# Pairwise order and 64-row halves in the first two groups of an attention layer on one core

## The edit

In the first two groups each round is worked off unit by unit: the scores of unit u, then the first 64-row halves of its masks, the first halves of the transposes of unit u-2, the second halves of the masks and, after a wait for the first halves, the second halves of the transposes. The two heads of a unit use opposite halves of the rows, and swap. A transposing half has 64 moving columns. The transposition of the factor stands in the second unit's step. ScalarE copies one more odd head per tile of these groups and lays two masks instead of four, those of unit 2. VectorE's order follows, the third group's loops are rewritten without being reordered, and the order of the bank uses is adapted.

```diff
--- before.py
+++ after.py
@@ -51,8 +51,8 @@
 SW = D + 2 * H
 ND = NU // 2
 NB = 7
-ODD_ON_ACT = ((2,), (1, 2), ())
-OVER_MASK = (((3, 1), (1, 1), (2, 0), (2, 1)), ((3, 1), (1, 1), (2, 0), (2, 1)), ((2, 0), (2, 1), (3, 1), (0, 0), (1, 0)))
+ODD_ON_ACT = ((0, 2), (0, 1, 2), ())
+OVER_MASK = (((2, 0), (2, 1)), ((2, 0), (2, 1)), ((2, 0), (2, 1), (3, 1), (0, 0), (1, 0)))
 FIN = ((0, 8), (8, 2))
 
 
@@ -92,13 +92,23 @@
     if d % 2:
         order = ((1, 0), (0, 0), (0, 1), (1, 1))
     else:
-        order = ((0, 0), (0, 1), (1, 1)) if late else ((1, 1), (0, 0), (0, 1))
+        order = ((0, 0), (0, 1), (1, 1)) if late else ((0, 1), (0, 0))
     return [(2 * d + 2 + i, hh) for i, hh in order if d + 1 < ND and laid(2 * d + 2 + i, hh)]
 
 
 def four(d):
 
     return [(2 * d + i // 2, i % 2) for i in range(4)]
+
+
+def paired(d):
+
+    return d < 4 * NT
+
+
+def half(j, n):
+
+    return slice(64 * j, min(64 * j + 64, n))
 
 
 def emptied(k):
@@ -145,6 +155,18 @@
 USES = []
 for _d in range(ND + 4):
     _w, _q = _d // 2, _d % 2
+    if paired(_d):
+        USES += [("s", 2 * _d, 0), ("s", 2 * _d, 1)]
+        if _d:
+            USES += [("t", 2 * _d - 2, 0), ("t", 2 * _d - 2, 1)]
+        USES += [("s", 2 * _d + 1, 0), ("s", 2 * _d + 1, 1)]
+        if _q == 1 and NT <= _w - 1:
+            USES += [("f", _w - 1)]
+        if _q == 1 and _w + 1 == 2 * NT:
+            USES += [("l", _w + 1)]
+        if _d:
+            USES += [("t", 2 * _d - 1, 0), ("t", 2 * _d - 1, 1)]
+        continue
     if _d < ND:
         USES += [("s",) + x for x in four(_d)]
     if _q == 0 and 2 * NT <= _w - 2 < NW - 1:
@@ -417,6 +439,8 @@
         s_nm = sem("shift_ready")
         s_exp = sem("exp_ready")
         s_t = sem("probs_transposed")
+        s_th = sem("first_halves_transposed")
+        s_mh = sem("first_halves_masked")
         s_pv = sem("values_summed")
         s_vfa = sem("first_values_kept")
         s_vfd = sem("values_merged")
@@ -903,7 +927,7 @@
             with act.If(act.value_load(flag[0:1, 0:1], min_val=0, max_val=P) > 0):
                 general()
 
-            def exps(u):
+            def exps(u, between=()):
                 w, p = u // 4, u % 4
                 g, c = w // NT, w % NT
                 n = GROUPS[g][1]
@@ -911,6 +935,9 @@
                 for hh in range(2):
                     act.activation(ws[g][u % 4][hh][:, 0:n], ws[g][u % 4][hh][:, 0:n], ACT.Exp, bias=nmx[:, u % 4, hh:hh + 1],
                                    accum_out=DG[g][:, c, 2 * p + hh:2 * p + hh + 1]).then_inc(s_exp, 1)
+                    if hh == 0:
+                        for x in between:
+                            lay_mask(*x)
 
             def lay_mask(u, hh):
                 w = u // 4
@@ -964,20 +991,31 @@
 
             for d in range(ND):
                 w, q = d // 2, d % 2
-                late = w >= 2 * NT
-                if q == 0:
-                    if late:
+                if paired(d):
+                    if d:
                         pairs(2 * d - 2)
-                    if NT <= w - 1:
+                    if q == 0 and NT <= w - 1:
                         change(w - 1)
-                    if 2 <= w <= NT + 1:
+                    if q == 0 and 2 <= w <= NT + 1:
                         keep(w - 2)
-                    if d >= 1 and not late:
-                        pairs(2 * d - 2)
+                    beside = lay_order(d) if q == 0 else []
+                    for u, hh in beside[:1]:
+                        lay_mask(u, hh)
+                    exps(2 * d, beside[1:])
+                    if q == 1 and w + 1 == 2 * NT:
+                        loser_k(w + 1)
+                    if d:
+                        pairs(2 * d - 1)
+                    exps(2 * d + 1)
+                    if q == 1:
+                        for u, hh in lay_order(d):
+                            lay_mask(u, hh)
+                elif q == 0:
+                    pairs(2 * d - 2)
+                    change(w - 1)
                     for u, hh in lay_order(d):
                         lay_mask(u, hh)
-                    if d >= 1:
-                        pairs(2 * d - 1)
+                    pairs(2 * d - 1)
                     exps(2 * d)
                     exps(2 * d + 1)
                 else:
@@ -986,13 +1024,10 @@
                     if 2 * NT <= w + 1 < NW:
                         loser_k(w + 1)
                     pairs(2 * d - 2)
-                    if not late:
-                        pairs(2 * d - 1)
                     for u, hh in lay_order(d):
                         if hh == 0:
                             lay_mask(u, hh)
-                    if late:
-                        pairs(2 * d - 1)
+                    pairs(2 * d - 1)
                     exps(2 * d)
                     for u, hh in lay_order(d):
                         if hh == 1:
@@ -1325,6 +1360,111 @@
                     if not laid(u, hh):
                         mm(use(("s", u, hh))[:, 0:n], identb[:, :], pen[w % 2][:, 0:n], start=False, stop=True).then_inc(s_s[i], 1)
 
+            mh, th = Count(pe, s_mh), Count(pe, s_th)
+
+            def pair_scores(u):
+                w, p = u // 4, u % 4
+                g, c = w // NT, w % NT
+                d0, n = GROUPS[g]
+                over = [laid(u, hh) for hh in range(2)]
+                if u in (1, 2):
+                    banks_left((2 * u - 2, 2 * u - 1))
+                for hh in range(2):
+                    if over[hh]:
+                        pe.wait_ge(s_laid, LAID_OF[u, hh] + 1)
+                    else:
+                        free(pe, ("s", u, hh))
+                for hh in range(2):
+                    last = mm(use(("s", u, hh))[:, 0:n], QT[64 * hh:64 * hh + 64, p, c * P:(c + 1) * P], KT[64 * hh:64 * hh + 64, p, d0:d0 + n],
+                              start=not over[hh], stop=over[hh], skip_group_check=over[hh])
+                    if over[hh]:
+                        last.then_inc(s_s[2 * (u % 2) + hh], 1)
+
+            def mask_half(u, part):
+
+                w, n = u // 4, GROUPS[u // 4 // NT][1]
+                bare = [hh for hh in range(2) if not laid(u, hh)]
+                if bare and part:
+                    pe.wait_ge(s_mh, mh.n)
+                elif bare:
+                    pe.wait_ge(s_pen, w + 1)
+                for hh in bare:
+                    rows = half((hh + part) % 2, P)
+                    last = mm(use(("s", u, hh))[:, 0:n], identb[rows, :], pen[w % 2][rows, 0:n], start=False, stop=(part == 1))
+                    if part:
+                        last.then_inc(s_s[2 * (u % 2) + hh], 1)
+                    else:
+                        mh.inc(last)
+
+            def turn_halves(u, part):
+
+                g, r = u // 4 // NT, rows_of(u // 4 % NT)
+                bl = blocks(g)
+                if part == 0:
+                    for hh in range(2):
+                        pe.wait_ge(s_exp, 2 * u + hh + 1)
+                        free(pe, ("t", u, hh))
+                for i, (a, rws, _) in enumerate(bl):
+                    for hh in range(2):
+                        rows = half((hh + part) % 2, r)
+                        last = mm(use(("t", u, hh))[0:rws, i * P + rows.start:i * P + rows.stop], ws[g][u % 4][hh][rows, a:a + rws], ident[rows, rows],
+                                  start=(part == 0 and i == 0), stop=(part == 1 and i == len(bl) - 1), is_transpose=True)
+                        if i == len(bl) - 1:
+                            if part:
+                                last.then_inc(s_t, 1)
+                            else:
+                                th.inc(last)
+
+            def factor_half(w, part):
+                if part == 0:
+                    pe.wait_ge(s_fo, w - NT + 1)
+                    free(pe, ("f", w))
+                rows = half(part, P)
+                for p in range(KC):
+                    last = mm(use(("f", w))[:, p * P + rows.start:p * P + rows.stop], fo[rows, p * P:(p + 1) * P], ident[rows, rows],
+                              start=(part == 0 and p == 0), stop=(part == 1 and p == KC - 1), is_transpose=True)
+                if part:
+                    last.then_inc(s_fp, 1)
+                else:
+                    th.inc(last)
+
...
+            def pair_step(d, i):
+
+                w, q = d // 2, d % 2
+                u, older = 2 * d + i, 2 * d - 2 + i
+                fac = i == 1 and q == 1 and NT <= w - 1
+                los = i == 1 and q == 1 and w + 1 == 2 * NT
+                pair_scores(u)
+                mask_half(u, 0)
+                if fac:
+                    factor_half(w - 1, 0)
+                if los:
+                    loser_half(w + 1, 0)
+                if d:
+                    turn_halves(older, 0)
+                mask_half(u, 1)
+                pe.wait_ge(s_th, th.n)
+                if fac:
+                    factor_half(w - 1, 1)
+                if los:
+                    loser_half(w + 1, 1)
```

(52 more changed lines are left out.)

## The program it belongs to

```python
q, k, v = heads(x_norm @ Wq + bq), heads(x_norm @ Wk + bk), heads(x_norm @ Wv + bv)
ws = einsum('ehd,ehd->eh', q[origin], k[destination]) * SCALE * edge_weights
e = exp(ws - segment_max(ws, origin)[origin])
att = e / (segment_sum(e, origin)[origin] + 1e-16)
values = segment_sum(att[:, :, None] * v[destination], origin)
values = (values @ W1 + b1) @ W2 + b2
x = x + (x_n + values) + linear_attention(x_n)       # x_n: normalised x
x = x + ffn(layernorm(x))                            # an integer shift on decoded digits
```

## The kernel as it stood

| | before |
|---|---|
| median of 3 runs | 711.39 us (710.29 to 711.73) |
| profiled execution, its own time | 711.16 us |
| its span | 709.4 us |
| TensorE (PE) busy | 684.4 us, 96% |
| TensorE weight loads (PEld) busy | 420.9 us, 59% |
| VectorE (DVE) busy | 544.6 us, 77% |
| ScalarE (ACT) busy | 397.0 us, 56% |
| GpSimd (POOL) busy | 400.5 us, 56% |

### Profiler output for the unedited kernel

How to read it: one execution, slowest core, us unless ns; L and a number is a source line. 1 busy time by engine, 2 the same in 40 slices (tenths; PEclk the granted TensorE clock), 3 DMA queues, 4 the chain that set the end, 5 groups by cost and what they waited for, 6 DMA issues and landing times.

```text
span 709.4 us, 13780 instructions
## 1 busy us (share of the span) xinstructions
PE 684.4 (96%) x4537; PEld 420.9 (59%) x4537; DVE 544.6 (77%) x1269; ACT 397.0 (56%) x943; POOL 400.5 (56%) x401
## 2 busy tenths in 40 slices
PE   6999999999999999999999999999999999999994
PEld 3544444854444453446777666776677776776771
DVE  3879895363324366278888898999999999999997
ACT  2443131232141021139889898898898886777671
POOL 3177777777777777777777777777740010010003
PEclk9999999999999999999999999999999999999998
DMA  9967799999774679015363544535546253353304
GB/s 281 390 221 259 277 349 331 341 356 363 274 265 151 231 244 360 4 27 219 129 235 124 203 161 162 203 123 157 203 148 220 82 201 111 116 186 115 104 2 144
DMA packets 71115, 143.12 MB, mean 202 GB/s; under 512 B 22565, under 2 KB 57137, under 8 KB 67079
## 3 DMA queue, kind: packets, MB, share of 16 engines
q1 hardware_dynamic: 48884, 120.06, 47.1%
q10 hardware_dynamic: 8464, 15.84, 6.4%
q0 software_dynamic: 13696, 6.33, 4.4%
HBM read 77.47 MB, written 64.80 MB: 201 GB/s over the span
## 4 chain that ended last, share of the span: by engine, by line
PE 86%; issue 4%; DVE 4%; DMA 3%; ACT 2%; ACTq 1%; DVEq 0%; POOLq 0%
PE bank L1092 19%; PE bank L1319 14%; PE bank L1077 14%; PE bank L1364 11%; PE bank L1342 10%; PE bank L1388 5%; PE bank L1326 4%; DVE AR L1841 2%; DMA AR<-in_L_mix_bp_dram 2%; PE bank L1370 2%; PE bank L1112 1%; ACT bank L920 1%; DMA AR<-kv_rows,xd 1%; PE bank L1104 1%; PE bank L1190 1%
## 5 line engine op out<-in xcount | busy, mean ns | idle before, releaser
L630 POOL DMA_INDIRECT w_tab<-pay,idx x330 | 335.8, 1018 | 124.5 <-issue 98.5
L912 ACT ACTIVATE AR<-AR,nmx 128x512 f32<-128x512 f32 (+1 forms) x180 | 118.5, 661 | 21.6 <-DVE nmx L1855 21.3
L1841 DVE CUSTOM_DVE_ANT_0 AR<-bank,AR,MX 128x512 f32<-128x512 f32 (+1 forms) x120 | 114.8, 985 | 8.3 <-PE bank L1326 7.3
L1319 PE MATMUL bank<-KT,QT 64*128 64x512 f32 (+1 forms) x480 | 108.9, 568 | 4.1 <-ACT bank L920 3.7
L1092 PE MATMUL bank<-AR 128*128 128x512 f32 (+1 forms) x240 | 106.4, 595 | 0.0
L1077 PE MATMUL bank<-AR 128*128 128x512 f32 (+1 forms) x288 | 105.6, 521 | 0.0
L1364 PE MATMUL bank<-AR,V 128*64 128x128 f32 (+1 forms) x1520 | 101.9, 274 | 0.1
L927 ACT ACTIVATE AR<-bank 128x512 f32<-128x512 f32 (+3 forms) x150 | 79.8, 553 | 23.6 <-PE bank L1342 22.8
L1364 PEld LDWEIGHTS bank<-AR,V 128*64 128x64 f32 x1520 | 85.0, 137 | 10.1 <-issue 9.0
L705 POOL DMA_INDIRECT AR<-kv_rows,xd x10 | 10.5, 1052 | 132.1 <-PE bank L1364 110.9
L1342 PE MATMUL bank<-ident,AR 128*128 128x128 f32 (+4 forms) x660 | 81.2, 270 | 0.5 <-DVE MX L1841 0.5
(11 more groups left out here) (272 smaller groups left out, 915.0 us busy)
## 6 DMA issues: line engine op xcount, KB each, us to landing
w_tab<-ztile SPq DMA_DIRECT2D x20, 2280.0 KB, 16.7
AR<-w_tab SPq DMA_DIRECT2D x20, 2048.0 KB
AR<-w_tab SPq DMA_DIRECT2D x10, 1344.0 KB
w_tab<-ztile SPq DMA_DIRECT2D x3, 1800.0 KB
w_tab<-pay,idx POOLq DMA_INDIRECT x330
w_tab<-ztile SPq DMA_DIRECT2D x2, 1700.0 KB, 21.2
kv_rows<-AR ACTq DMA_DIRECT2D x9, 256.0 KB
kv_rows<-V ACTq DMA_DIRECT2D x9, 256.0 KB
```

The costliest lines, as they stand in the source:

```text
L630: pool.indirect_dma_start(out=w_tab, out_offset=bass.IndirectOffsetOnAxis(ap=idx[:, k, j:j + 1], axis=0), in_=pay[:, k % RING, j, :], in_o ...
L912: act.activation(ws[g][u % 4][hh][:, 0:n], ws[g][u % 4][hh][:, 0:n], ACT.Exp, bias=nmx[:, u % 4, hh:hh + 1], accum_out=DG[g][:, c, 2 * p + ...
L1319: last = mm(bs[hh][:, 0:n], qs[hh], KT[64 * hh:64 * hh + 64, p, d0:d0 + n], start=not over[hh], stop=over[hh], skip_group_check=over[hh])
L1841: v.tensor_tensor_reduce(out=ws[g][u % 4][hh][:, 0:n], in0=use(("s", u, hh))[:, 0:n], in1=Wt[w % 2][:, 0:n, h], scale=1.0, scalar=MX[g - 1 ...
```

## Forecast, written ahead of the run

TensorE was taken to bound the first two groups, VectorE soon after. Transposes 2.0 less masks 0.4 less waits 1.0 gave 0.6 us per tile, about 11 us over 20 tiles, hence 700.5 us (689 to 716).

## Measured

Slower: a run takes 0.53% more time than it did.

The changed kernel takes 715.1 us (median of ten runs, 712.35 to 716.99) against 711.35 us for the kernel before in the same runs. The ratio is 1.0053, with a 95% interval of 1.0036 to 1.0071: slower by half a per cent. The profiled execution took 714.36 us, its span is 712.5 us. TensorE is busy for 676.9 us (684.4 before), ScalarE for 386.3 (397.0), VectorE for 543.1 (544.6).

What follows compares the result with a forecast made beforehand.

Steps and rivals of the forecast that it cites:

- Which resource bounds the tiles: First two groups: TensorE, busy 78.92 and 78.28 of 80 us, must give any gain; VectorE takes over soon after.
- The transposes shorten from 1.91 to about 0.9 us a round: TensorE, each round: 16 slots of 0.054 us for paired halves instead of 1.91 us, 1.0 us less.
- The forecast's opposite case: The two heads' weight loads serialize at 0.12 us each; transposes stay at 1.91 us or more, kernel about 735 us; slower: 0.26.
- Two masks back on TensorE for 0.4 us: Per tile, two masks return from ScalarE to TensorE at 0.2 us each, costing 0.4 us in all.
- four short waits for 1.0 us a tile: Each of four pair steps waits for its first halves, exposing pipeline tail and weight load: 0.25 us each, 1.0 in all.
- the forecast's 2.0 less 1.0: Per tile of two rounds: 2.0 us saved on transposes, less 1.0 us for the pair steps' waits.
- the net of 0.6 us: Saving per tile in the first two groups: 2.0 - 0.4 - 1.0 = 0.6 us.
- about 11 us over 20 tiles: Whole saving: 0.6 us per tile over the first two groups' 20 tiles, first and last taken off.
- VectorE loses one copy of about 0.65 us per tile: VectorE sheds one copy, about 0.65 us per tile; its second-group ceiling, 6% idle, permits the gain but little more.

## Afterwards

### Why the prediction was wrong

**Which resource bounds the tiles.** The prediction said that TensorE bounds both groups and that VectorE takes over soon after. In the first group this held: with nine tenths of VectorE in use, a tile fell from 12.4 to 11.75 us. In the second group VectorE was already too near: the forecast's tile of 12.4 us would have had to hold 12.2 us of its work.

**The transposes shorten from 1.91 to about 0.9 us a round.** The pace was right: eight halves pass in 0.26 us, 32 at that pace in about 1.0 us. The Trainium skill has the same cause in "TensorEngine Tiling (Array Packing)", Key Properties (tiles of the array load and multiply in parallel), and the trace agrees. The forecast's opposite case, weight loads one after another, did not occur: eight loads of 138 ns a record passed within 0.36 us.

**Two masks back on TensorE for 0.4 us, and four short waits for 1.0 us a tile.** No row stood behind the estimate of 0.25 us for each wait. The runs bear it out in part: sixteen halves with nothing between them took 0.79 us, 0.27 us more than twice 0.26. Over a tile of the first group the transposes with all their waits fell from 3.68 to 2.66 us, which is the forecast's 2.0 less 1.0. The masks cost 0.61 us instead of 0.4, and scores and values, which the forecast left alone, gave 0.32 us back. So the net of 0.6 us, measured as 0.65 to 0.73, was right in its main term and by some luck in the rest. The new division of copies and masks alone, in the old order, cost 0.17 us a tile in the first group and 0.09 us in the second; the kernel took 714.01 us with it. With pairwise halves in the first group only the kernel took 709.71 us, 0.9977 of the time before.

**The step that failed: "about 11 us over 20 tiles".** The saving was carried from the first group to the second, on busy time alone. The main cause of the slowdown is a wait that exists only in the second group. Its rounds also transpose a factor, which makes nine uses of a ring of seven banks. In the old order that did no harm: the sixteen transposes of such a round took 1.83 to 1.85 us, but for once 2.01. In the new order the factor stands ahead of the second unit's transposes, and these need the bank that VectorE is reading from the first unit. TensorE stood 0.88 us once per tile (6.8 us over eight), and VectorE then 0.70 us for the masks queued behind it. Tiles grew from 13.0 to 13.7 us, 6.5 us in all, which is more than the first group's 5.9 us of gain. With the second mask halves put ahead of the waiting transposes the tile took 13.35 us and the kernel 710.67 us; with the values put there as well, the wait was gone and the tile took 13.08 us, the kernel 710.57 us. In the profiled execution of that last variant the granted clock was 0.50 for 6.8 us at the start of the third group, which took back an estimated 3.4 us. The factor was in the diff and in the kernel before; what was not done is to count seven uses back in the new order. Without the wait the second group only stood where it was before the change, so the forecast of 12.4 us a tile would have missed there in any case.

**A second miss: "VectorE loses one copy of about 0.65 us per tile".** The copy went, but VectorE's busy time per tile of the second group did not: 109.08/116 of 13.0 us before and 103.63/116 of 13.7 us after are both 12.2 us, and so it was with masks and values moved ahead of the wait (104.72/112 of 13.08 us). So VectorE had no room for a shorter tile, which is why the second group gained nothing once the wait was gone; this part is argued from busy times. The trace shows one place where the time went. A unit's shift needs the maxima of both heads. Before, it stood behind the next unit's first weighting and cost 0.07 us; now it follows its own weighting directly, and the next weighting starts 0.35 us later than it could. Between 440 and 556 us two weightings with nothing between them start 1.06 to 1.10 us apart in both kernels. With a shift between them it is 1.13 to 1.16 us in the kernel before, as here at 483.85 and 484.99:

```profile
483.85 1.14 DVE L1841 CUSTOM_DVE_ANT_0 AR<-bank,AR,MX 128x512 f32<-128x512 f32 x1
...
484.92 0.16 DVE L1855 TENSOR_SCALAR nmx<-MX 128x2 f32<-128x2 f32 x1
484.99 1.13 DVE L1841 CUSTOM_DVE_ANT_0 AR<-bank,AR,MX 128x512 f32<-128x512 f32 x1
```

In the changed kernel it is 1.42 to 1.44 us:

```profile
480.25 1.16 DVE L1984 CUSTOM_DVE_ANT_0 AR<-bank,AR,MX 128x512 f32<-128x512 f32 x1
...
481.52 0.17 DVE L1998 TENSOR_SCALAR nmx<-MX 128x2 f32<-128x2 f32 x1
481.67 1.15 DVE L1984 CUSTOM_DVE_ANT_0 AR<-bank,AR,MX 128x512 f32<-128x512 f32 x1
```

That this delay is what ate the copy was read from the traces and not tried by itself. Of VectorE's order only the place of the next tile's mask was tried: back ahead of the rescaling, with TensorE's wait for the bank still 6.1 us over eight tiles, it gave 13.35 us a tile and 712.65 us. So half of the loss can be had back at the tile's boundary as well.

**What stays open.** The start of the first group lost 2.17 us. The guess that the 3.6 us of linear attention, now done behind the transposes and not in the wait for the exponentials, were the reason fell: put back into the wait, the stretch took 35.25 us against 34.71 us, as ScalarE's copies, which wait for transposes, stand ahead of its next exponentials. Why the same total loss appears in both orders wasn't settled. It is also open how far below 13.08 us the second group would come with both remedies, the work moved into the wait and the next tile's mask made earlier, and with VectorE's shifts put back behind other work.

### What to carry to other kernels

When a ring of buffers is shared by several uses, recount for every kind of round, in the new order, who held the buffer so many uses back; the same uses in a new order can turn a free buffer into a round trip between two engines. Work that another engine waits for belongs ahead of work that may itself wait. A gain seen in one stage is not to be carried to the next one whose list of work differs, even where busy shares look alike.

### What the runs showed of the hardware that was not expected

- Eight transposing halves of 64 rows (four whole blocks) take 0.26 us, where four 128-row transposes take 0.46 us (1.84 us for sixteen). The weight loads of 128 columns, 138 ns a record, overlap: eight pass within 0.36 us. With no other work between the first and the second halves most of the gain is lost: sixteen take 0.79 us, and 32 take 1.79 us against 1.84 us for sixteen whole ones.
- On VectorE a small operation directly behind the accumulating one whose maxima it reads, and for whose semaphore it waits, delays the next start by 0.35 us; with one other weighting in between, it costs 0.07 us.
- At the start of the third group TensorE stood 1.68 us in the run with masks and values moved ahead, and from within this wait on the granted clock was 0.50 (1.2 GHz) for 6.8 us; in the changed kernel, after 1.55 us at the same place, it stayed at 1.00 (2.4 GHz).
